# Early-fusion transformer block on eight cores: a longer matmul warm-up, GpSimd's share of image 1's Q and K, and split operands for image 4's down projection

## The chip, the cores and the metric

One Trainium2 chip, eight cores, one launch. Each core computes 4 of the 32 images alone; no core talks to another. The time is device microseconds of the slowest core. A core has the matmul engine PE (with its weight loads, PEld), the vector engine DVE, the scalar engine ACT, GpSimd (POOL) and SyncE (SP), which issues most DMAs. The engines run their own instruction streams and wait for each other by semaphores.

## The reference

Per image: 196 patches of 768 values are projected to 192 (a class token ahead of them), 128 text rows are appended, so that there are 325 tokens. Then one transformer block:

```python
h = concat(embed(x), txt)                                  # (325, 192)
q, k, v = heads of layernorm(h) @ qkv_w                    # 12 heads of 16
q, k = rotary(rms_norm(q)), rotary(rms_norm(k))
h = h + softmax(causal(0.12 * q @ k.T)) @ v @ c_proj_w.T
n = layernorm(h)
ffn(e) = (silu(n @ gate[e]) * (n @ up[e])) @ down[e]       # e = 0 shared, 1 to 3 routed, inner size 384
out = h + ffn(0) + sum over e = 1..3 of weight[e] * ffn(e) # top 2 of 3, by a sigmoid router
```

## The kernel before

Images are counted from 1 in this text and from 0 in the code (`b`). Tokens stand in three tiles of 128, 128 and 70 rows (tiles 1, 2, 3; `t` = 0, 1, 2 in the code); transposed, an image has 326 columns. All matmuls go through `mm` (L528), the transposes of the normalized rows through `turned` (L532), those of Q and K through `qk_tile` (L852). A product that has to be exact is either a plain float32 matmul, which the profile shows as two records, or a sum of rounded products: an operand is split into a high part (rounded to `fp32r` by an ACT copy) and a low part (operand minus high part, by DVE or POOL), and each product of parts is one record.

The order of the work is written out by hand for each engine. A start handles image 1 alone and overlaps it with the loading of weights; then `turns` runs four turns, in which image i's feed-forward part (FFN) stands beside image i+1's attention and image i+2's Q, K and V. The last turn has only image 4's FFN.

**The start.** SP loads the embedding weights with image 1's columns in two halves, constants, text, the projection weights (`w_rows`) and then the columns of images 2 and 3. PE multiplies ones by ones (`WARM_COLS`, 512 and 256 columns) while it waits, embeds image 1 as each half lands (`embed_halves`, 24 records), runs `LOAD_STEPS` = 4 more filler matmuls, embeds image 2's first tile, and turns image 1's normalized rows (`norm1_turn(0)`) when DVE has made the moments, POOL the inverse root (L1350 to L1356) and ACT the scaled rows (L1100). Q, K and V of image 1 follow. For Q and K, DVE multiplies by the rotation's cosines and sines (`rotate`), sums squares (L1539), takes eight Newton steps for the inverse root (`rms_step`, L1557 to L1566), adds the rotation's products (`rotate_add`, L1548), adds image 3's embedding to its bias (`first_sum(2)`, L1497), scales the three tiles (`rms_scale`, L1578), and makes the low parts (`low_part`, L1584) of the high parts that ACT copies. PE turns each tile as its low part is there (`first_groups`), with `keep_warm` filling gaps (7 and 3 matmuls of 512 columns). Only then come image 2's projections and image 1's scores; the scores of pairs 3 and later need Q and K doubled by DMAs, and POOL issues those for Q (L447) after ACT's and DVE's copies (`keep_q`, `keep_upper_q`).

In the later turns POOL already does such work for images 3 and 4: `rotate` of two tiles, `rotate_add` (L1374) and `pool_low_part` (L1382).

**The last turn.** For each of 12 units (four FFNs of three 128-row chunks) PE makes the gate and the up product, ACT the tanh of the gate (L1108), and DVE the product h in two instructions (L1461, L1468); PE starts unit k when h of unit k - 3 is there. POOL has nothing to do. Then PE runs the down projections FFN by FFN (`down`): per tile three chunks of a float32 matmul of 192 columns, h being the stationary operand. DVE adds each result to the output (`sum_up`, L1484 for FFN 0, L1487 for the others) with the router's weight, which its `route_pick` steps make in between; SP stores two tiles, then the last.

Lines that say more than a sentence, of the last turn on PE:

```python
for t in range(TILES):
    down(0, t, b3, A)
pe.wait_ge(h_ready.sem, h_ready.at(b3, UNITS))
down(1, 0, b3, A)
down(1, 1, b3, A)
...
pe.wait_ge(summed.sem, summed.at(b3, 2))
down(3, 0, b3, A)
```

Of the kernel before, what the change touches and what calls it, by code (L numbers as in the profile page):

```python
# [92 lines left out]
WARM_BANK, WARM_COLS = (7, 2, 4), [512, 256]  # L93
LOAD_STEPS, WARM_STEPS = 4, [7, 2, 3, 5, 2]
# [4 lines left out]
FIRST_SCORE_UNIT = 3  # L99
EARLY_SCORES, EARLY_BANK = 2, [4, 6]  # L100
# [6 lines left out]
START_EMBED_BANK, START_XT_BANK, START_YT_BANK = [EMBED_BANK, 4, 5, 7], [XT_BANK, 4], 0  # L107
# [61 lines left out]
def build(nc, first, x_cols, txt, w_rows, w_ffn, w_down, constants, out):  # L169
    with ExitStack() as ctx:  # L170
# [95 lines left out]
        s_first_divided = ctx.enter_context(nc.semaphore("first_heads_divided"))  # L266
        s_hidden = ctx.enter_context(nc.semaphore("hidden_made"))
# [52 lines left out]
        early_low = signal("low_parts_of_later_images", TILES - 1)  # L320
        last_low = signal("last_low_part_of_later_images", 1)
# [32 lines left out]
        def accumulator(e, t, b, A=True):  # L354

            a, c = outer(b + 1)
            bank = ((PROJ_BANK, XT_BANK, YT_BANK, PROJ_BANK) if A else (a, c, PROJ_BANK, a))[e]
            return ps[0:TILE_COLS[t], bank + t // 2, (t % 2) * DIM:(t % 2 + 1) * DIM]

# [165 lines left out]
        def _(pe):  # L525
# [383 lines left out]

            def turn(i, D, L, A, F):  # L910
# [33 lines left out]
                else:  # L944
                    for t in range(TILES):
                        down(0, t, b3, A)
                    pe.wait_ge(h_ready.sem, h_ready.at(b3, UNITS))
# [140 lines left out]
        def _(act):  # L1088
# [218 lines left out]
            act.wait_ge(qk_lo.sem, qk_lo.at(0, TILES))  # L1307
# [23 lines left out]
        def _(pool):  # L1331
# [53 lines left out]

            def turn(i, D, L, A, F):
                if A and i > 1:
# [66 lines left out]
        def _(dve):  # L1454
# [16 lines left out]
            def sum_up(n, b, A=True):  # L1471
# [17 lines left out]
                last.then_inc(summed.sem, 1)  # L1489

# [90 lines left out]
            def low_part(t, b):  # L1581
# [3 lines left out]
                                ALU.subtract).then_inc(qk_lo.sem if b < 2 else last_low.sem, 1)  # L1585
# [113 lines left out]

            def turn(i, D, L, A, F):  # L1700
# [34 lines left out]
                if F:  # L1735
                    sum_up(0, b3, A)
                    sum_up(1, b3, A)
# [23 lines left out]
                for n in range(2, 4):  # L1761
                    sum_up(n, b3, A)
                if L:
                    low_part(TILES - 1, b1)
                for n in range(4, 6):
                    sum_up(n, b3, A)
# [3 lines left out]
                if not L:  # L1770
                    sum_up(6, b3, A)
# [69 lines left out]
            for t in range(TILES):  # L1841
                low_part(t, 0)
# [34 lines left out]
            sum_up(7, BATCH - 1, False)  # L1877
# [62 lines left out]
```

## Time and profile before

| what | value |
|---|---|
| median of 3 runs (lowest, highest) | 242.05 us (240.31, 242.65) |
| the profiled execution: its own time | 241.88 us |
| its span, slowest core (core 7) | 239.8 us |
| spans of the eight cores | 236.2 to 239.8 us |
| PE busy, share of the span | 227.4 us, 95% |
| DVE busy | 160.5 us, 67% |
| ACT busy | 122.9 us, 51% |
| POOL busy | 80.7 us, 34% |

The profile is of one execution, and its engine rows are of the slowest core. A span runs from the first to the last instruction of a core; the execution's own time is 2.1 us longer. Matmuls are pipelined, so that the length of one record overlaps the next; what one costs is read from the distance of starts, or from the time of many divided by their count.

### The profile page before, as it was taken

To read this page: it belongs to the slowest core of one execution; us is meant where nothing else is said; L and a number is where in the kernel's file an instruction comes from. 1 tells how busy PE (TensorE), PEld (TensorE's weight loads), DVE (VectorE), ACT (ScalarE), POOL (GpSimd) and SP (SyncE) were. 2 spreads that over 40 slices of the span, in tenths; PEclk is the share of its full clock that TensorE was granted. 3 is DMA by queue.
4 is the path that set the end of the run, shared out by engine and by line. 5 is a ranking of instruction groups with operands and counts; after the bars stand their busy time and mean duration, and the time that the engine had idled before them with its cause. 6 is when DMAs were issued, how large, how long until landed. Compare 5 with 4: busy or idle time off the path is not lost.

```text
span 239.8 us, 4601 instructions; the slowest of 8 cores (236.2 to 239.8 us)
## 1 busy us (share of the span) xinstructions
PE 227.4 (95%) x1757; PEld 202.1 (84%) x1757; DVE 160.5 (67%) x445; ACT 122.9 (51%) x253; POOL 80.7 (34%) x129
## 2 busy tenths in 40 slices
PE   4799999989999999999999999999999999999994
PEld 1768979869898887999978879999888798999994
DVE  6047999948659864799855548898555466566752
ACT  2034969766738874543857844547666313232200
POOL 7020207013947740263395511633755102000000
PEclk9999999999999999999999999999999999999999
DMA  6999604101550000000340000002400000100001
GB/s 135 292 317 308 238 1 127 44 3 33 137 198 0 0 3 1 3 0 0 92 120 0 4 0 4 0 0 88 123 0 3 3 0 0 46 0 0 3 0 42
DMA packets 7029, 14.18 MB, mean 59 GB/s; under 512 B 1484, under 2 KB 4832, under 8 KB 6880
## 3 DMA queue, kind: packets, MB, share of 16 engines
q1 hardware_dynamic: 5984, 11.89, 15.8%
q0 software_dynamic: 1024, 2.00, 3.5%
q8 instruction: 14, 0.23, 0.4%
q14 instruction: 7, 0.06, 0.1%
HBM read 8.89 MB, written 1.00 MB: 41 GB/s over the span
## 4 chain that ended last, share of the span: by engine, by line
PE 78%; DVE 7%; ACT 6%; DMA 4%; issue 2%; POOL 1%; POOLq 0%; DVEq 0%; ACTq 0%
PE ps L528 73%; PE ps L532 4%; DMA once<-in_first 3%; DMA qt_up<-qt_up 2%; ACT probs L1120 1%; ACT wide L1100 1%; DVE qk_split L1584 1%; PE ps L852 1%; ACT qt_up L1091 1%; ACT qt L1091 1%; DVE stats L1504 1%; POOL rstd L1352 1%; DVE rotated L1578 1%; ACT once L1108 1%; ACT wf L1091 1%
## 5 line engine op out<-in xcount | busy, mean ns | idle before, releaser
L528 PE MATMUL ps<-xt,wf 128*128 128x326 f32 (+1 forms) x480 | 81.6, 326 | 1.1 <-ACT qt_up L1091 0.7
L528 PEld LDWEIGHTS ps<-xt,wf 128*128 128x128 f32 (+1 forms) x480 | 68.8, 188 | 7.7 <-issue 4.2
L528 PE MATMUL ps<-w_down_s,ht 128*128 128x192 f32 (+1 forms) x288 | 49.6, 328 | 0.0
L528 PEld LDWEIGHTS ps<-w_down_s,ht 128*128 128x128 f32 (+1 forms) x288 | 44.3, 174 | 1.8
L1461 DVE SCALAR_TENSOR_TENSOR once<-once,ps 128x326 f32<-128x326 f32 x48 | 23.6, 492 | 30.9 <-ACT once L1108 30.8
L1120 ACT ACTIVATE probs<-ps 128x792 f32<-128x792 f32 (+1 forms) x48 | 31.4, 668 | 15.3 <-PE ps L528 14.9
L1108 ACT ACTIVATE once<-ps 128x326 f32<-128x326 f32 x48 | 21.2, 442 | 26.2 <-PE ps L528 26.0
L1468 DVE TENSOR_TENSOR ht<-once,ps 128x326 f32<-128x326 f32 x48 | 23.8, 495 | 1.6
L1344 POOL TENSOR_TENSOR probs<-probs,const 128x512 f32<-128x512 f32 x17 | 20.2, 1190 | 11.2 <-ACT probs L1120 11.1
L1100 ACT ACTIVATE wide<-h,rstd 128x192 f32<-128x192 f32 (+1 forms) x30 | 14.4, 520 | 11.2 <-POOL rstd L1356 11.2
L528 PE MATMUL ps<-qt,kt 128*128 128x198 f32 (+4 forms) x72 | 16.9, 272 | 1.3 <-ACT probs L1120 0.8
L447 POOL DMA_DIRECT2D qt<-qt x16 | 8.9, 557 | 26.9 <-ACT qt_up L1091 25.8
L1487 DVE SCALAR_TENSOR_TENSOR o<-ps,route,o 128x192 f32<-128x192 f32 (+1 forms) x36 | 13.0, 407 | 5.3 <-PE ps L528 5.3
L528 PE MATMUL ps<-qt_up,kt 128*128 128x198 f32 (+4 forms) x72 | 16.4, 265 | 0.0
L528 PE MATMUL ps<-probs,v_ones 128*32 128x326 f32 (+2 forms) x288 | 14.1, 334 | 0.0
L528 PE MATMUL ps<-wa_hi,xt 128*128 128x288 f32 (+1 forms) x48 | 13.9, 305 | 0.1
L528 PEld LDWEIGHTS ps<-qt,kt 128*128 128x128 f32 (+3 forms) x72 | 11.6, 171 | 2.4 <-ACT probs L1120 1.5
L1350 POOL TENSOR_TENSOR rstd<-mean_var,power 128x3 f32<-128x3 f32 x8 | 1.6, 198 | 35.9 <-DVE mean_var L1509 35.8
L528 PE MATMUL ps<-once 128*128 128x192 f32 (+1 forms) x48 | 11.0, 385 | 2.4 <-DMA once<-in_first 2.4
L528 PEld LDWEIGHTS ps<-probs,v_ones 128*32 128x32 f32 (+1 forms) x288 | 8.0, 109 | 5.8 <-issue 1.1
L1091 ACT ACTIVATE rotated<-ps 128x384 f32<-128x384 f32 (+1 forms) x16 | 7.6, 476 | 10.0 <-PE ps L528 10.0
L528 PEld LDWEIGHTS ps<-once 128*128 128x128 f32 (+1 forms) x48 | 8.7, 199 | 3.9 <-issue 3.1
(137 smaller groups left out, 380.7 us busy)
## 6 DMA issues: line engine op xcount, KB each, us to landing
ht<-in_w_ffn SPq DMA_DIRECT2D x2, 768.0 KB, 10.2
raw_apart<-in_w_ffn SPq DMA_DIRECT2D x2, 768.0 KB, 14.1
kt<-kt SPq DMA_DIRECT2D x16, 81.5 KB, 2.6
probs<-in_x_cols SPq DMA_DIRECT2D x2, 591.0 KB, 9.4
once<-in_first SPq DMA_DIRECT2D x2, 583.5 KB, 7.2
w_down_s<-in_w_down SPq DMA_DIRECT2D x1, 1152.0 KB, 7.2
probs<-in_w_rows SPq DMA_DIRECT2D x1, 772.0 KB, 8.1
out<-o SPq DMA_DIRECT2D x4, 192.0 KB
```

The costliest lines, as they stand in the source:

```text
L447: queue.dma_start(f32(q[row + 1 - kept:row + H:2, pairs, :]), f32(q[row + kept:row + H:2, pairs, :])).then_inc(done, 16)
L528: return nc.tensor.matmul(dst, lhs, rhs, start=first, stop=last)
L532: return nc.tensor.transpose(dst, src, ident[0:n, 0:n])
L852: return nc.tensor.transpose(ps[:, bank, tile_cols(t)].bitcast(F32R), x, ident_r[0:c, 0:c])
L1091: return nc.scalar.activation(dst, src, ACT.Copy)
L1100: return nc.scalar.activation(dst, src, ACT.Identity, bias=coef[:, 3, t:t + 1], scale=coef[:, 0, t:t + 1])
L1108: nc.scalar.activation(tanh_g[:, k % 2, :], ps[:, unit_banks(k, b)[0], 0:COLS], ACT.Tanh, scale=0.5).then_inc(tanh_done.sem, 1)
L1120: nc.scalar.activation(dst, src, ACT.Exp, scale=ATTN_SCALE / ROOT_GAIN ** 2).then_inc(exp_done.sem, 1)
L1344: nc.gpsimd.tensor_tensor(d, d, shaped(causal[:], [[0, 2], [0, 2], [1, P]]), ALU.mult).then_inc(masked.sem, 1)
L1461: v.scalar_tensor_tensor(out=gated[:, k % 2, :], in0=tanh_g[:, k % 2, :], scalar=1.0, in1=ps[:, unit_banks(k, b)[0], 0:COLS], op0=ALU.add, ...
L1468: v.tensor_tensor(ht[:, k, :], gated[:, k % 2, :], ps[:, unit_banks(k, b)[1], 0:COLS], ALU.mult).then_inc(h_ready.sem, 1)
L1487: last = v.scalar_tensor_tensor(out=o[0:c, t, :], in0=d, scalar=route[0:c, 6, t, e - 1:e], in1=o[0:c, t, :], op0=ALU.mult, op1=ALU.add)
```

## The change

The constants: three warm-up matmuls of 512 columns instead of one of 512 and one of 256, 5 filler matmuls instead of 7, another bank for image 2's transposes. In the start, POOL makes the rotation adds and the low parts of tiles 1 and 2 of image 1, DVE that of tile 3; image 3's `first_sum` stands behind the scalings; PE turns image 2's rows before the filler matmuls and waits for image 3's sum later. In the last turn ACT copies the high parts of h and of the down weights, POOL makes the low parts, into buffers that nothing else uses by then, and PE multiplies, for FFNs 0 to 2, tiles 1 and 2: high h with high and low weights side by side (384 columns), low h with high weights (192); for tile 3 of all four FFNs: three products of 192 columns; for FFN 3, tiles 1 and 2: the float32 product as before. DVE sums both halves of the 384 columns.

```diff
-WARM_BANK, WARM_COLS = (7, 2, 4), [512, 256]
-LOAD_STEPS, WARM_STEPS = 4, [7, 2, 3, 5, 2]
+WARM_BANK, WARM_COLS = (7, 2, 4), [512, 512, 512]
+LOAD_STEPS, WARM_STEPS = 4, [5, 2, 3, 5, 2]
+W_LAST_UNITS = UNITS // 3
+LAST_BANK = (6, 4, 2)
+W_LAST_BEHIND = {1: 0, 3: 1, 5: 2}
-START_EMBED_BANK, START_XT_BANK, START_YT_BANK = [EMBED_BANK, 4, 5, 7], [XT_BANK, 4], 0
+START_EMBED_BANK, START_XT_BANK, START_YT_BANK = [EMBED_BANK, 4, 5, 7], [XT_BANK, 0], 0
...
+        def last_accumulator(e, t):
+            c = TILE_COLS[t]
+            if t == TILES - 1:
+                return ps[0:c, e % 2, 0:DIM]
+            if e == FFNS - 1:
+                return ps[0:c, LAST_BANK[0], t * DIM:(t + 1) * DIM]
+            return ps[0:c, LAST_BANK[e] + t, 0:2 * DIM]
...
             def first_groups(b, bank):
                 for t in range(TILES):
-                    if b < 2:
-                        pe.wait_ge(qk_lo.sem, qk_lo.at(b, t + 1))
+                    if b == 1:
+                        pe.wait_ge(qk_lo.sem, qk_lo.at(0, t + 1))
                     elif t < TILES - 1:
-                        pe.wait_ge(early_low.sem, early_low.at(b - 2, t + 1))
+                        pe.wait_ge(early_low.sem, early_low.at(max(b - 1, 0), t + 1))
                     else:
-                        pe.wait_ge(last_low.sem, last_low.at(b - 2, 1))
+                        pe.wait_ge(last_low.sem, last_low.at(max(b - 1, 0), 1))
...
+            def last_down(e, t):
+                b, cols, acc = BATCH - 1, tile_cols(t), last_accumulator(e, t)
+                if t == 0:
+                    pe.wait_ge(h_ready.sem, h_ready.at(b, min(UNITS, UNITS - 2 + e)))
+                    pe.wait_ge(s_h_last_high, CHUNKS * (e + 1))
+                    pe.wait_ge(s_h_last_low, CHUNKS * (e + 1))
+                    pe.wait_ge(s_w_last_low, 3)
+                if e == FFNS - 1 or e == 2 and t == TILES - 1:
+                    pe.wait_ge(summed.sem, summed.at(b, 4 if e == FFNS - 1 and t == TILES - 1 else 2))
+                for c in range(CHUNKS):
+                    u, first, last = CHUNKS * e + c, c == 0, c == CHUNKS - 1
+                    if t == TILES - 1:
+                        mm(acc, h_last(u, 0)[:, cols], w_last(u, 0), first, False)
+                        mm(acc, h_last(u, 0)[:, cols], w_last(u, 1), False, False)
+                        done = mm(acc, h_last(u, 1)[:, cols], w_last(u, 0), False, last)
+                    elif e == FFNS - 1:
+                        done = mm(acc, ht[:, u, cols], w_down_s[:, u, :], first, last)
+                    else:
+                        mm(acc, h_last(u, 0)[:, cols], w_last_both(u), first, False)
+                        done = mm(acc[:, 0:DIM], h_last(u, 1)[:, cols], w_last(u, 0), False, last)
+                if t:
+                    done.then_inc(down_done.sem, 1)
...
+            norm1_turn(1, False, START_XT_BANK[1])
             pe.wait_ge(h0_ready.sem, h0_ready.at(1, 2))
             keep_warm(0, WARM_BANK[2])
-            pe.wait_ge(h0_ready.sem, h0_ready.at(2, 2))
-            norm1_turn(1, False, START_XT_BANK[1])
...
+            pe.wait_ge(h0_ready.sem, h0_ready.at(2, 2))
             project_qkv(1, 1, False, START_QKV_BANK[1])
...
+            def last_h_high(k):
+                act.wait_ge(h_ready.sem, h_ready.at(BATCH - 1, k + 1))
+                copy(h_last(k, 0), ht[:, k, :]).then_inc(s_h_last_high, 1)
+            def last_w_high(j):
+                copy(w_last_piece(j, 0), w_down_s[:, j * W_LAST_UNITS:(j + 1) * W_LAST_UNITS, :]).then_inc(s_w_last_high, 1)
...
+                    if not A and k >= 2:
+                        last_h_high(k - 2)
+                    if not A and k in W_LAST_BEHIND:
+                        last_w_high(W_LAST_BEHIND[k])
...
+                if not A:
+                    for k in range(UNITS - 2, UNITS):
+                        last_h_high(k)
...
+            def last_h_low(k):
+                pool.wait_ge(s_h_last_high, k + 1)
+                nc.gpsimd.tensor_tensor(h_last(k, 1), ht[:, k, :], f32(h_last(k, 0)), ALU.subtract).then_inc(s_h_last_low, 1)
...
             def turn(i, D, L, A, F):
+                if not A:
+                    for k in range(UNITS):
+                        last_h_low(k)
+                        if k in W_LAST_BEHIND:
+                            last_w_low(W_LAST_BEHIND[k])
+                    return
...
             for b in range(2):
                 inverse_root(b, n1_moments, mean_var, rstd, n1_root, n1_ready)
+            rotate_add(0)
+            for t in range(TILES - 1):
+                pool_low_part(t, 0)
...
+            def last_sum(n):
...
+                tiles = ((0, 1), (2,))[n % 2]
+                halves = 2 if n % 2 == 0 and e < FFNS - 1 else 1
+                for half in range(halves):
+                    if half:
+                        dve.wait_ge(s_half_summed, e + 1)
+                    for t in tiles:
+                        c = TILE_COLS[t]
+                        d = last_accumulator(e, t)[:, half * DIM:(half + 1) * DIM]
+                        last = v.scalar_tensor_tensor(out=o[0:c, t, :], in0=d,
...
             start_rotate(0)
-            rotate_add(0)
+            for t in range(TILES):
+                rms_scale(t, 0)
             dve.wait_ge(s_txt[2], 64)
             first_sum(2)
-            for t in range(TILES):
-                rms_scale(t, 0)
-            for t in range(TILES):
-                low_part(t, 0)
+            low_part(TILES - 1, 0)
```

`last_w_low` is to `last_w_high` what `last_h_low` is to `last_h_high`; `w_last_piece` covers four units of weights (768 columns).

## Rows read from the trace of the kernel before

**Rows 1.** The page, part 4: the chain that ended last, by engine.
```profile
PE 78%; DVE 7%; ACT 6%; DMA 4%; issue 2%; POOL 1%; POOLq 0%; DVEq 0%; ACTq 0%
```
**Rows 2.** The core view: span and mean granted clock of a core.
```profile
core 5: 238.0 us, clock 0.999
...
core 7: 239.8 us, clock 1.000
```
**Rows 3.** PE to 14.5 us: image 1's embedding on cores 7 and 5, the warm-up's timeline.
```profile
L528 PE MATMUL ps<-once x24: 323/464/657, 7.3 to 13.2; 128*128 128x192 f32 x12, 128*69 128x192 f32 x12
...
L528 PE MATMUL ps<-once x24: 323/326/430, 7.5 to 11.5; 128*128 128x192 f32 x12, 128*69 128x192 f32 x12
...
1.94 2.93 PE L528 MATMUL ps<-v_ones 128*128 128x512 f32 x4 [1.94 <-POOL v_ones L1430]
```
**Rows 4.** Windows (PE, PEld, DVE, ACT busy, PEclk) and timeline of that embedding, core 7.
```profile
7.31:11.15 3.84, 3.84 (x12) 3.37 (x13) 0.00 (x0) 0.00 (x0) 1.00 0.97 304
...
11.28 2.20 PE L528 MATMUL ps<-once 128*128 128x192 f32 x12
```
**Rows 5.** The chain that ended last in order of time: start us, us, what.
```profile
19.36 0.76 PE ps L532 x6
...
30.60 0.61 DVE h L1497 x2
...
32.62 1.42 DVE qk_split L1584 x3
...
34.08 0.84 PE ps L852 x8
```
**Rows 6.** PE's timeline around image 4's last projection, and in the last turn.
```profile
196.13 0.28 PE L528 MATMUL ps<-wa_lo,yt 128*128 128x192 f32 x1
...
197.13 0.25 PE L528 MATMUL ps<-wa_hi,yt 128*70 128x192 f32 x1
...
197.57 0.49 PE L528 MATMUL ps<-w_down_s,ht 128*70 128x192 f32 x2
...
212.71 12.22 PE L528 MATMUL ps<-xt,wf 128*128 128x326 f32 x80
224.77 11.86 PE L528 MATMUL ps<-w_down_s,ht 128*128 128x192 f32 x72
```
**Rows 7.** DVE's timeline from 226 us to the end: the sums.
```profile
227.47 0.87 DVE L1484 SCALAR_TENSOR_TENSOR o<-ps,h 128x192 f32<-128x192 f32 x3
...
229.85 0.74 DVE L1487 SCALAR_TENSOR_TENSOR o<-ps,route,o 128x192 f32<-128x192 f32 x2 [0.81 <-PE ps L528]
...
236.67 0.41 DVE L1487 SCALAR_TENSOR_TENSOR o<-ps,route,o 70x192 f32<-70x192 f32 x1 [0.23 <-PE ps L528]
```
**Rows 8.** Image 2's columns: the issue in the timeline, the landing in the DMA view.
```profile
5.62 0.76 SPq L478 DMA_DIRECT2D probs<-in_x_cols  x1
...
probs<-in_x_cols SPq DMA_DIRECT2D x1, 591.0 KB, 9.8
```
**Rows 9.** DVE and POOL beside each other (timeline), and two lines over all turns.
```profile
105.82 1.54 POOL L1374 TENSOR_TENSOR rotated<-rotated,crossed 128x288 f32<-128x288 f32 x2
...
105.99 0.67 DVE L1557 TENSOR_SCALAR rms<-rms 128x72 int32<-128x72 int32 x1
106.70 0.76 DVE L1559 TENSOR_TENSOR rms<-rms 128x72 f32<-128x72 f32 x1
...
L1557 DVE TENSOR_SCALAR rms<-rms x4: 198/436/674, 27.9 to 154.7; 128x72 int32<-128x72 int32 x4
...
L1382 POOL TENSOR_TENSOR qk_split<-rotated,qk_split x4: 1015/1046/1084, 110.5 to 160.2; 128x384 fp32r<-128x384 f32 x4
```
**Rows 10.** POOL's timeline: the doubling of later Q pairs.
```profile
39.50 0.55 POOL L447 DMA_DIRECT2D qt<-qt  x1 [1.15 <-DVE qt_up L1778]
```
**Rows 11.** POOL's 768-column subtraction, and ACT's timeline in the last turn.
```profile
L1412 POOL TENSOR_TENSOR wf<-ht,wf x1: 1854/1854/1854, 64.9 to 64.9; 128x768 fp32r<-128x768 f32 x1
...
210.46 0.45 ACT L1108 ACTIVATE once<-ps 128x326 f32<-128x326 f32 x1 [1.05 <-PE ps L528]
```

More of the change, by code:

```diff
@@ L266, in build @@
         s_first_divided = ctx.enter_context(nc.semaphore("first_heads_divided"))
+        s_w_last_high = ctx.enter_context(nc.semaphore("last_down_weights_high"))
+        s_w_last_low = ctx.enter_context(nc.semaphore("last_down_weights_low"))
+        s_h_last_high = ctx.enter_context(nc.semaphore("last_h_high"))
+        s_h_last_low = ctx.enter_context(nc.semaphore("last_h_low"))
+        s_half_summed = ctx.enter_context(nc.semaphore("last_halves_summed"))
         s_hidden = ctx.enter_context(nc.semaphore("hidden_made"))
@@ L358, in accumulator, with flat, w_last, w_last_both @@
             return ps[0:TILE_COLS[t], bank + t // 2, (t % 2) * DIM:(t % 2 + 1) * DIM]
+        def flat(tile, at, n):
+            return shaped(tile[:], [[1, n]], at)
+        def w_last(u, part):
+            return flat((kt, qt, qt_up)[u // W_LAST_UNITS], u % W_LAST_UNITS * 2 * DIM + part * DIM, DIM)
+        def w_last_both(u):
+            return flat((kt, qt, qt_up)[u // W_LAST_UNITS], u % W_LAST_UNITS * 2 * DIM, 2 * DIM)
+        def w_last_piece(j, part):
+            return shaped((kt, qt, qt_up)[j][:], [[2 * DIM, W_LAST_UNITS], [1, DIM]], part * DIM)
+        def h_last(u, part):
+            n = part * UNITS + u
+            for tile, at, count in ((qk_split, 0, 7), (xt, 0, 4), (yt, 0, 4), (wa_hi, 0, 2), (wa_lo, 0, 2), (wb, 0, 2),
+                                    (kt, (PAIRS - 1) * COLS, 1), (qt, (PAIRS - 1) * COLS, 1), (qt_up, (PAIRS - 1) * COLS, 1)):
+                if n < count:
+                    return flat(tile, at + n * COLS, COLS)
+                n -= count
+        def last_accumulator(e, t):
[5 more added lines that the diff above has]
+            return ps[0:c, LAST_BANK[e] + t, 0:2 * DIM]
         def y_wide(b):
@@ L944, in turn @@
                 else:
-                    for t in range(TILES):
-                        down(0, t, b3, A)
-                    pe.wait_ge(h_ready.sem, h_ready.at(b3, UNITS))
+                    for e in range(FFNS):
+                        for t in range(TILES):
+                            last_down(e, t)
+                    return
                 if A:
@@ L1306, in _ @@
                 start_keep_q(g, 0)
-            act.wait_ge(qk_lo.sem, qk_lo.at(0, TILES))
+            act.wait_ge(early_low.sem, early_low.at(0, TILES - 1))
+            act.wait_ge(last_low.sem, last_low.at(0, 1))
             for t in range(TILES):
@@ L1489, in sum_up @@
                 last.then_inc(summed.sem, 1)
+            def last_sum(n):
+                b, e = BATCH - 1, n // 2
+                dve.wait_ge(down_done.sem, down_done.at(b, n + 1))
+                if n == 0:
+                    dve.wait_ge(stored.sem, stored.at(b - 1, 32))
+                if n == 2:
+                    dve.wait_ge(pick_chain.sem, pick_chain.at(b, 7))
+                if e:
+                    dve.wait_ge(summed.sem, summed.at(b, n - 1))
+                tiles = ((0, 1), (2,))[n % 2]
[7 more added lines that the diff above has]
+                        last = v.scalar_tensor_tensor(out=o[0:c, t, :], in0=d,
+                                                      scalar=route[0:c, 6, t, e - 1:e] if e else 0.5,
+                                                      in1=o[0:c, t, :] if e or half else h1[0:c, t, :],
+                                                      op0=ALU.mult, op1=ALU.add)
+                    last.then_inc(s_half_summed if half < halves - 1 else summed.sem, 1)
             def first_sum(b):
@@ L1697, in route_pick, with add_up @@
                 last.then_inc(pick_chain.sem, 1)
+            def add_up(n, b, A):
+                if A:
+                    sum_up(n, b)
+                else:
+                    last_sum(n)
             def turn(i, D, L, A, F):
@@ L1735, in turn @@
                 if F:
-                    sum_up(0, b3, A)
-                    sum_up(1, b3, A)
+                    for n in range(2):
+                        add_up(n, b3, A)
                 if A:
@@ L1770, in turn @@
                 if not L:
[L1771 removed]
+                    add_up(6, b3, A)
             def keep_upper_q(g):
@@ L1835, in _ @@
             start_rotate(0)
-            rotate_add(0)
+            for t in range(TILES):
+                rms_scale(t, 0)
             dve.wait_ge(s_txt[2], 64)
             first_sum(2)
-            for t in range(TILES):
-                rms_scale(t, 0)
-            for t in range(TILES):
-                low_part(t, 0)
+            low_part(TILES - 1, 0)
             for h in range(2):
```

17 lines of the change are left out of this document (11 added, 6 removed).

## Prediction

> **What bounds the kernel now.** I read the chain of waits first: the matmul engine PE holds 78% of it [rows 1], so a part of the change counts only where it shortens PE's own stream or something PE waits for. The core view came second. The metric is the slowest of eight cores; here that is core 7 with 239.8 us, while core 5 has 238.0 [rows 2]. From there I went to three places of core 7's timeline: the start (to 20 us), the preparation of image 1 (26 to 44 us), and what follows the last gate and up product (from 224.8 us).
>
> At the start the two cores differ in one thing. Both get the first half of image 1's columns (the reader's image 1 is the code's image 0) at about 7.3 us, after PE had warmed up on 4 matmul records and sat idle for 2.4 us. On core 7 the first 12 of the 24 embedding records take 3.84 us, 0.32 us each, and the next 12 take 2.20 us, 0.165 each. The granted clock stands at 1.00 in that window too, but the spacing is that of the lower of PE's two levels, 1.2 GHz, and then that of 2.4 GHz. Core 5 runs all 24 at the fast spacing: first start 7.5, last 11.5 us [rows 3, 4]. Everything behind follows by dependence: moments, root, normalization, PE's transposes at 19.36 [rows 5].
>
> In the preparation of image 1's Q and K the vector engine DVE is the path: Newton steps, two rotation adds, image 3's embedding sum (30.60, 0.61), three scalings (to 32.62), three low parts (1.42), and then PE's last transposes of the first groups at 34.08 [rows 5].
>
> At the end PE runs the down projections of the last image in one piece, 72 records in 11.86 us, and DVE waits for it: the last add starts when PE ends and takes 0.41 [rows 6, 7].
>
> **The sum's base.** The profiled execution took 241.88 us with a span of 239.8, so 2.1 us lie around it; the median of the three runs shown is 242.05. I change 241.88; it stands 0.17 below that median.
>
> **Part 1, the warm-up of three 512-column matmuls.** Before: 4 records in 2.93 us [rows 3]; two of 512 columns and two of 256, so a 512-column record takes about 0.85 at the slow level, and six take 5.1. PE then works from 1.94 to at most 7.1 us without a gap and meets core 7's data at 7.3. I take it that the embedding runs at the fast spacing throughout, as on core 5: 24 x 0.165 = 4.0, end 11.4 instead of 13.5 [rows 4], 2.1 us earlier. Not all of it arrives. The four filler matmuls behind it (8 records of 0.43) reach to 14.8, and image 2's columns, issued at 5.62, land 9.8 later, at 15.4 [rows 8]. PE then embeds their first tile (12 records, 2.0) and turns image 1 at 17.5 where it did so at 19.36 [rows 5]: 1.8 us gained. Core 5, which had the fast spacing already, keeps its 238.0 and becomes the slowest: 239.8 - 238.0 is 1.8 as well [rows 2]. I take -1.8. The bounds: 0, if the rate rises no earlier, and -2.1. The longer warm-up may keep PE beyond the arrival of data on cores that get them sooner; core 5 shows that these have to lose before they matter.
>
> **Part 2, GpSimd's (POOL's) share.** DVE gives up the two rotation adds and two of three low parts, and image 3's sum moves behind the scalings. Taken alone, the scalings would start where the adds did, near 29.9 (30.60 less two adds), instead of 31.2, POOL's low parts would follow, and PE's 34.08 would become 33.3: -0.75. But the trace shows what the two engines do to each other. In the turn of image 3 the same two POOL adds run from 105.82 for 1.54 us (0.77 each), and DVE's first Newton step beside them takes 0.67 and the second 0.76, where the first takes 0.20 at the start, with POOL idle. Each ends just after the POOL add that it met [rows 9]. Now the adds move to exactly that place: DVE's last product ends just ahead of the Newton steps (its first start 27.9), so POOL runs from about 27.45 to 29.0, the first step ends at 28.3 instead of 28.1 and the second at 29.1 instead of 28.35. The Newton steps end 0.75 later, the scalings start at 30.7, only 0.5 earlier than the 31.2 of before. Then POOL's low part takes 1.05 against DVE's 0.47 [rows 5, 9], and there are two in a row. The first may start at 32.0, behind ScalarE's high part and DVE's third scaling, and ends at 33.05; the second ends at 34.1, or at 34.4 if DVE's own low part (tile 3) goes between them; if it goes behind, that one ends at 34.45. PE's last transposes start at 34.5 to 34.6: 0.45 late.
>
> The Trainium skill (SBUF — State Buffer, section "Who interferes with whom") says that a DVE instruction with two SBUF inputs and a GpSimd instruction that reads SBUF exclude each other for a whole instruction, and that the order of issue decides. The trace agrees for the Newton steps (0.67 for 0.20). By that rule DVE's low part goes between POOL's two; part 2 then costs 0.2, and by the other order 0.45.
>
> Some of the 0.45 is given back: DVE's copies of K and Q start at most 0.2 late in the better order, and the doubling of later Q pairs by POOL's DMA at 39.50 waits for DVE, not for PE [rows 10]; the scores behind wait for that DMA. So the loss is 0.2 to 0.45; I take +0.3, with -0.75 as the other end. Two filler matmuls fewer, the earlier transposes of image 2 and the moved wait for image 3's sum cost nothing: PE waits for the low parts meanwhile, 0.7 us idle. If that cover went, they would cost 0.7 of PE at most.
>
> **Part 3, the down projection with split operands.** The last turn gains 15 ScalarE copies and 15 POOL subtractions. ScalarE has 1.05 us idle in each unit of 1.49 [rows 11]; a copy of h costs about 0.45 like the tanh of the same shape, and three copies of weights at most 1.05; where both meet, one unit is up to 0.5 late and the next absorbs it, since PE needs h three units later. POOL's 768-column subtraction takes 1.85 [rows 11]; for 326 columns I interpolate 0.87 between 0.77 (288) and 1.05 (384) [rows 9]. POOL works 12 x 0.87 + 3 x 1.85 = 16.0 us from 211.4 on (third tanh and a copy). From its second part, near 213.5, five parts of h and three of the weights make 9.9, so the weights are ready near 223.4, before PE wants them at 224.8. The last low part of h, which can't start before DVE's last product and a copy (PE's last product ends at 224.9, a tanh of 0.45 and DVE's two products follow, then the copy: near 227), ends at 228.4 behind its two neighbours, four us before FFN 3 needs it.
>
> PE: in FFNs 0 to 2 and tiles 1 and 2, two records of 0.165 become one of 384 columns and one of 192. From neighbours: 192 columns take 0.111 (9 records from 196.13 to 197.13), 326 take 0.153 (80 in 12.22), so 384 take 0.176 by proportion. With 70-column weights 192 take 0.088 (5 from 197.13 to 197.57) [rows 6]; there 3 replace 2 x 0.163. Sum: 18 x 0.287 + 12 x 0.264 + 12 x 0.163 (FFN 3's two tiles as before) = 10.3 against 11.7: -1.45, so PE would end at 235.1.
>
> But DVE has to sum twice as much for those tiles, and here it meets POOL again. Its routing work just ahead of the first sum, mostly two-input instructions on SBUF, falls on POOL's last three subtractions (225.9, a copy after the last tanh, to 228.4). By the Newton steps it waits for each, so the first sum starts near 228.75 instead of 227.47 [rows 7]. From there: sums and routing of before 1.57 (the engine was done at 229.04, 0.81 before 229.85), four short adds instead of two, +0.6; then 2 x 0.74 + 0.1 + 0.41 = 2.0 for each of FFNs 1 and 2, then 0.74 and 0.41: 228.75 + 2.2 + 4.0 + 1.2 = 236.15, against 237.08. DVE ends the kernel now, and 0.9 is gained. I take -0.9; the bounds are -1.45 (no blocking: PE ends at 235.1 and the last add follows) and -0.5 (each later sum 0.06 slower still).
>
> **Sum.** 241.88 - 1.8 + 0.3 - 0.9 = 239.5 us.
>
> **Rivals.** (a) No blocking: DVE and POOL run side by side, as DVE's products with PSUM operands do. Then 241.88 - 1.8 - 0.75 - 1.45 = 237.9. For it: only two Newton steps a turn show the stall, and POOL's instructions are short. Against: these are the very instructions. (b) The rate doesn't rise earlier. PE was busy for 2.93 us once and still ran slow at 7.3 on core 7. Then 241.88 + 0.3 - 0.9 = 241.3. Against: core 5, after the same warm-up, was fast. (c) Slower: POOL's operand parts come too late. PE may not start an FFN before POOL's parts are there, and POOL may suffer from DVE what DVE suffers from POOL. At 1.5 times the 16.0 us the last part ends at 211.4 + 24 = 235.4; FFN 3's 2.75 and the last add 0.45 follow, 238.6, which eats parts 1 and 2. At 1.7 times it is 238.6, the end 241.8, and the time 241.88 - 1.5 + 4.7 = 245.1. Against: in that stretch DVE works on PSUM operands.
>
> **How the numbers follow.** Forecast 0.54, (a) 0.26, (b) 0.16, (c) 0.04. The forecast's own range is 238.7 to 240.3 (part 2 and 3 by their bounds). 237.2 to 241.3 takes in most of (a) and (b) and leaves out (c) and tails. One per cent, about what a measurement of this kernel can tell from no change, is 239.6: (a) and some 0.55 of the forecast lie below, 0.56; (c) is slower, 0.04; the rest is 0.40.
>
> **What would show it.** Part 1: 24 embedding records at 0.165 on every core, PE's first turn near 17.5. Part 2: DVE's first two Newton steps at 0.4 to 0.8 instead of 0.2; PE's last first-group transposes 0.4 late by part 2 alone. Part 3: 84 records in about 10.3, routing drawn out past 228, DVE without gaps to the end. Steps at 0.2, or PE waiting in front of an FFN, would make me wrong.

## The result, and the profile after

The changed kernel took 255.68 us (median of 4 executions, 255.11 to 255.80), the kernel before 242.35 beside it (240.31 to 267.94): a ratio of 1.0592, 95% interval 1.0537 to 1.0647. It came out slower, where 239.5 was forecast. To read that number one has to know that in all four executions of the changed kernel two or three pairs of cores had a mean granted clock of 0.88, that the ratio compares them with executions of the kernel before without such a drop, and that the ratios further down are taken over undisturbed executions of both kernels (4 of 12 for e18). The same kernel, repeated in two later groups, came out at 240.70 and 240.45 us, 0.9954 and 0.9935 of the kernel before.

The core view of the traced execution comes first here (span and mean granted clock of a core; it answers to [rows 2]):

```profile
core 1: 238.1 us, clock 0.992
core 2: 252.8 us, clock 0.881
core 3: 253.7 us, clock 0.881
core 4: 252.8 us, clock 0.880
core 5: 253.4 us, clock 0.880
...
core 7: 236.5 us, clock 1.000
```

Four cores are 15 us longer than the other four, which ran the same instructions and would have made the kernel faster. No wait explains that: on the page's chain of core 3, PE's share has gone up ([rows 1]), and the page's slices (the span in 40 parts, tenths) show PE as full as ever at a lower clock:

```profile
PE   6899989999999999999999999999999999999994
...
PEclk9988888888888888888888888889999999999999
...
PE 84%; DMA 5%; ACT 4%; DVE 3%; issue 2%; POOL 2%; SPq 0%; DVEq 0%; ACTq 0%; POOLq 0%
```

The windows of core 3 (us, PE busy, granted clock, DMA share, GB/s) give the stretch:

```profile
6.00:11.90 5.90, 5.25 (x28) 1.00 0.93 284
11.95:172.40 160.45, 158.16 (x1139) 0.81 0.20 61
172.50:250.00 77.50, 76.62 (x600) 1.00 0.07 21
```

What 0.81 costs is read from PE's timeline of core 3 (the first two lines) and core 7 (the last two), the same work in the same turns:

```profile
131.11 1.63 PE L570 MATMUL ps<-xt,wf 128*128 128x326 f32 x8
...
156.92 2.60 PE L570 MATMUL ps<-w_down_s,ht 128*128 128x192 f32 x12
...
119.32 1.47 PE L570 MATMUL ps<-xt,wf 128*128 128x326 f32 x8
...
142.03 2.16 PE L570 MATMUL ps<-w_down_s,ht 128*128 128x192 f32 x12
```

The plain float32 products take 1.20 times as long, the gate and up products only 1.11 times. If all of PE's time went by the clock, 160.45 us at 0.81 would have lost some 30 us; the spans lost some 16.

The cores that kept their clock show the steps of the prediction. From core 7's timeline, start and preparation (start us, us, engine, line, what), then the last turn; the lines answer to [rows 3 to 7, 9]. A time in brackets is idle time of the engine just before, and what ended it:

```profile
1.94 5.49 PE L570 MATMUL ps<-v_ones 128*128 128x512 f32 x6 [1.94 <-POOL v_ones L1536]
7.22 4.50 PE L570 MATMUL ps<-once 128*128 128x192 f32 x24
...
17.61 0.76 PE L574 MATMUL ps<-const,wide 128*128 128x128 f32 x6 [0.50 <-ACT wide L1159]
...
25.75 1.56 POOL L1461 TENSOR_TENSOR rotated<-rotated,crossed 128x288 f32<-128x288 f32 x2 [1.42 <-DVE rotated L1665]
...
26.13 0.48 DVE L1691 TENSOR_SCALAR rms<-rms 128x72 int32<-128x72 int32 x1
26.65 0.76 DVE L1693 TENSOR_TENSOR rms<-rms 128x72 f32<-128x72 f32 x1
...
28.24 0.23 DVE L1693 TENSOR_TENSOR rms<-rms 128x72 f32<-128x72 f32 x1
...
30.40 2.37 POOL L1469 TENSOR_TENSOR qk_split<-rotated,qk_split 128x384 fp32r<-128x384 f32 x2 [3.09 <-ACT qk_split L1159]
...
31.53 0.37 PE L894 MATMUL ps<-ident_r,qk_split 128*128 128x128 f32 x2 [0.88 <-POOL qk_split L1469]
...
32.82 1.00 PE L894 MATMUL ps<-ident_r,qk_split 128*128 128x128 f32 x10 [0.92 <-POOL qk_split L1469]
...
33.66 0.39 PE L570 MATMUL ps<-wa_hi,xt 128*128 128x288 f32 x1
...
210.62 12.22 PE L570 MATMUL ps<-xt,wf 128*128 128x326 f32 x80
222.69 0.34 PE L570 MATMUL ps<-kt,qk_split 128*128 128x384 f32 x1
222.86 0.25 PE L570 MATMUL ps<-kt,yt 128*128 128x192 f32 x1
...
224.84 0.43 DVE L1813 TENSOR_TENSOR route<-route 128x3 f32<-128x3 f32 x1
...
225.22 0.76 POOL L1476 TENSOR_TENSOR qt_up<-ht,yt 128x326 fp32r<-128x326 f32 x1
...
225.27 0.73 DVE L1815 TENSOR_TENSOR route<-route 128x3 f32<-128x3 f32 x1
...
226.33 0.61 DVE L1619 SCALAR_TENSOR_TENSOR o<-ps,h 128x192 f32<-128x192 f32 x2
...
228.65 3.59 DVE L1619 SCALAR_TENSOR_TENSOR o<-ps,route,o 128x192 f32<-128x192 f32 x10
232.40 1.21 DVE L1619 SCALAR_TENSOR_TENSOR o<-ps,route,o 128x192 f32<-128x192 f32 x3 [0.16 <-PE ps L570]
```

The embedding runs all 24 records in 4.50 us without a gap. The two Newton steps beside POOL's adds take 0.48 and 0.76. PE then waits twice for POOL's low parts, 0.88 and 0.92, and begins image 2's projections at 33.66. At the end the last gate and up product is done at 222.84 and DVE's last add at 233.61: 10.77 us, where it was 237.08 - 224.93 = 12.15 [rows 6, 7].

### The profile page after: what moved, and what is told of

It is laid out like the page before. It is cut to its first block, busy times and chain, and to the rows that moved or that the text cites. A ratio compares the mean times of both kernels' runs of the same rounds, so it can differ in the third digit from the quotient of the medians.

```text
span 253.7 us, 4670 instructions; the slowest of 8 cores (236.5 to 253.7 us)
## 1 busy us (share of the span) xinstructions
PE 244.6 (96%) x1769; PEld 216.9 (85%) x1769; DVE 163.7 (65%) x447; ACT 129.6 (51%) x268; POOL 100.6 (40%) x148
## 4 chain that ended last, share of the span: by engine, by line
PE 84%; DMA 5%; ACT 4%; DVE 3%; issue 2%; POOL 2%; SPq 0%; DVEq 0%; ACTq 0%; POOLq 0%
PE ps L570 77%; PE ps L574 5%; DMA once<-in_first 3%; DMA qt_up<-qt_up 2%; PE ps L894 1%; ACT qt_up L1159 1%; ACT qt L1159 1%; POOL qk_split L1469 1%; ACT wide L1168 1%; ACT once L1176 1%; DVE rms L1693 0%; DVE stats L1638 0%; POOL rstd L1439 0%; ACT wf L1159 0%; POOL qt L489 0%
## 5 line engine op out<-in xcount | busy, mean ns | idle before, releaser
L570 PE MATMUL ps<-xt,wf 128*128 128x326 f32 (+1 forms) x480 | 86.1, 340 | 0.7 <-ACT qt_up L1159 0.3
L570 PEld LDWEIGHTS ps<-xt,wf 128*128 128x128 f32 (+1 forms) x480 | 73.0, 203 | 7.3 <-issue 4.2
L570 PE MATMUL ps<-w_down_s,ht 128*128 128x192 f32 (+1 forms) x228 | 44.1, 352 | 0.0
L570 PEld LDWEIGHTS ps<-w_down_s,ht 128*128 128x128 f32 (+1 forms) x228 | 38.6, 190 | 1.8
L570 PE MATMUL ps<-qt_up,kt 128*128 128x198 f32 (+5 forms) x73 | 17.8, 282 | 0.0
L570 PE MATMUL ps<-probs,v_ones 128*32 128x326 f32 (+2 forms) x288 | 15.9, 368 | 0.0
L570 PE MATMUL ps<-wa_hi,xt 128*128 128x288 f32 (+1 forms) x48 | 15.3, 331 | 0.0
L570 PEld LDWEIGHTS ps<-qt_up,kt 128*128 128x128 f32 (+3 forms) x73 | 13.2, 191 | 0.0
L1450 POOL TENSOR_TENSOR crossed<-rotated,const 128x192 f32<-128x192 f32 x4 | 2.4, 595 | 26.3 <-ACT rotated L1159 26.3
L1159 ACT ACTIVATE xt<-ps 128x326 fp32r<-128x326 f32 x16 | 6.2, 439 | 12.2 <-PE ps L574 12.2
```

The source lines that it names most:

```text
L570: return nc.tensor.matmul(dst, lhs, rhs, start=first, stop=last)
L1159: return nc.scalar.activation(dst, src, ACT.Copy)
```

## The experiments

"Drop" means here: a pair of cores or more at a mean granted clock below 0.95. The kernels of a group ran on one chip with the kernel before beside them; groups 2 and 6 shared one chip, groups 4 and 5 another, and the chip of the first comparison is not recorded. Times are medians of all executions, those with a drop included; letters such as K or L are theories that the expectations name.

| group | kernel | us | ratio, 95% interval | executions with a drop |
|---|---|---|---|---|
| 1 | changed kernel, first comparison | 255.68 | 1.0592 [1.0537, 1.0647] | 4 of 4 |
| 2 | e1, long warm-up alone | 256.43 | none | 3 of 4 |
| 2 | e2, all but the warm-up | 241.88 | 1.0006 [0.9976, 1.0037] | 0 of 10 |
| 2 | e3, GpSimd's share alone | 243.27 | 1.0049 [1.0021, 1.0077] | 0 of 10 |
| 2 | e4, down projection alone | 241.02 | 0.9963 [0.9934, 0.9992] | 0 of 10 |
| 3 | e5, two 512s | 241.47 | 0.9972 [0.9945, 1.0000] | 0 of 10 |
| 3 | e6, long warm-up, ones embedded | 240.24 | 0.9939 [0.9912, 0.9966] | 0 of 9 |
| 3 | e7, long warm-up, no fillers | 242.70 | 1.0032 [1.0008, 1.0056] | 0 of 10 |
| 3 | e8, four 512s | 242.05 | 0.9996 [0.9956, 1.0037] | 1 of 10 |
| 4 | e9, changed kernel | 240.70 | 0.9954 [0.9935, 0.9972] | 0 of 12 |
| 4 | e10, warm-up and down projection | 239.09 | 0.9887 [0.9856, 0.9918] | 0 of 5 |
| 4 | e11, changed, ones embedded | 240.69 | 0.9962 [0.9943, 0.9980] | 1 of 12 |
| 4 | e12, two 512s, down projection | 240.37 | 0.9948 [0.9918, 0.9979] | 0 of 12 |
| 5 | e13, changed kernel | 240.45 | 0.9935 [0.9914, 0.9955] | 0 of 12 |
| 5 | e14, changed, ones embedded | 240.60 | 0.9942 [0.9916, 0.9968] | 0 of 8 |
| 5 | e15, changed, real fillers | 240.43 | 0.9940 [0.9918, 0.9962] | 0 of 11 |
| 5 | e16, changed, pauses filled | 239.60 | 0.9891 [0.9855, 0.9927] | 1 of 6 |
| 6 | e17, five 512s, down projection | 245.77 | none | 0 of 6 |
| 6 | e18, the same, ones embedded | 244.00 | 0.9949 [0.9908, 0.9990] | 1 of 12 |

The kernel before dropped in 12 of its 128 executions (by group 1 of 4, 4 of 25, 0 of 30, 3 of 29, 2 of 23, 2 of 17; the one of group 1 is told by its 267.94 us). The drops are not all alike. In eight of these 12 (group 1's by its time alone) all four cores of one die stand at 0.81 to 0.87 and the time is 267 to 271 us; two have a pair at 0.87 and 260 us; only the two of group 6 have the pair at 0.88 and the 255 to 257 us that e1, e8, e16 and the changed kernel of group 1 show whenever they drop.

**The parts alone (group 2).** e1 is the kernel before with the first line, e2 the changed kernel without it; e3 and e4 are the changed kernel with the old warm-up and with part 2 or part 3 only.

```diff
-WARM_BANK, WARM_COLS = (7, 2, 4), [512, 256]
+WARM_BANK, WARM_COLS = (7, 2, 4), [512, 512, 512]
```

> Part 1 alone: the kernel before with three warm-up matmuls of 512 columns. Theory A (the warm-up brings all cores to the upper level together, and the granted clock then falls to 0.81 on two or more pairs of cores at 11 to 12 us): most executions at 256 to 258 us, with four or more cores at a mean clock of 0.88 and a span 15 us above the others. Rival B (the fall belongs to parts 2 or 3, or to the chip and not to the change): all cores at 1.00, and 240.2 us, 1.8 under the kernel before, as the prediction's first term said.

> Parts 2 and 3 without part 1: the changed kernel with the old warm-up of 512 and 256 columns. Theory A: the clock stays at 1.00 from the embedding on; 242.05 + 0.3 - 1.4 = 240.9 us, up to 242.3 if on the slowest core PE's wait for the low parts lets the clock fall to the lower level for 3.4 us, as it did on cores 1 and 6 of the changed kernel. Rival B: 255 us again, with cores at 0.88.

> Part 2 alone: POOL's rotation adds and low parts for image 1, with 5 filler matmuls. Blocking theory: the first two Newton steps take 0.5 and 0.75 us, PE's last first-group transposes come 0.7 us later after the projections' start than the 12.3 of before, and the time is 0.3 us above the kernel before; where PE's wait lets the clock fall for 3.4 us, 1.6 above. Rival (no blocking on the path): 0.75 under the kernel before.

> Part 3 alone: the last down projection with split operands. Theory: DVE's last add ends 10.8 us after PE's last gate and up product, 12.15 before, on every core; 240.6 us, 1.4 under the kernel before. Rival (the summing of both halves binds DVE, as predicted): 0.9 under it.

The drop came with the warm-up here: in three of e1's four executions, with cores 2 and 3 at 0.88 and spans near 254, and in none of the thirty of e2 to e4. (The four drops of the kernel before in this group are of the kind with a whole die.) e1's one execution without a drop took 240.27, 1.7 under the 241.99 of the kernel before: the term of part 1, without the clock. Part 2 alone costs 1.3 us, part 3 alone gains 1.0.

**What about the warm-up brings the drop (group 3).** e5 and e8 change the list of columns only; e6 and e7 are e1 with one edit each:

```diff
+ones = v_ones[:].rearrange("p a t h s -> p (a t h s)")
...
-last = mm(ps[0:n, EMBED_BANK + t, 0:DIM], x_part(0, i, slice(t * P, t * P + n)),
-          w_tok_part(i), i == 0, i == KT - 1)
+last = mm(ps[0:n, EMBED_BANK + t, 0:DIM], ones[:, 0:n],
+          ones[:, 0:DIM], i == 0, i == KT - 1)
...
-LOAD_STEPS, WARM_STEPS = 4, [7, 2, 3, 5, 2]
+LOAD_STEPS, WARM_STEPS = 0, [7, 2, 3, 5, 2]
```

> The kernel before with a warm-up of two 512-column matmuls (4 records instead of 4 with half the columns in two of them). Theory L (what lowers the clock to 0.81 on pairs of cores is the embedding of real data, run at the full rate on all cores in the same few microseconds): the cores still reach the upper level by about 5.5 us, the embedding runs at 0.165 us a record on every core, and some executions show a pair of cores at a mean clock near 0.88 with spans near 253, median 254 to 257. Rival W (the amount of warm-up work itself): two thirds of the work, fewer or no such executions, median 240 to 242. Rival C (the cores' rise to the upper level within 2 to 3 us of each other, whatever they multiply): as L.

> The kernel before with a warm-up of three 512-column matmuls; image 1's patch embedding multiplies ones by ones in place of columns and weights (24 records of the same shapes, waiting for the same loads), so image 1's values differ from the reference. Theory L: no pair of cores at 0.81, mean clocks 0.99 to 1.00 on all cores in every execution, median 240 to 241.5. Rivals W and C: as the longer warm-up alone, most executions with pairs at a mean clock of 0.88 and a median of 255 to 257.

> The kernel before with a warm-up of three 512-column matmuls and without the four filler matmuls (ones by ones) behind image 1's embedding. Theory L: fillers of ones hardly load the array, so their absence changes nothing in the drop to 0.81: median 254 to 257, drop at 11 to 12 us. Rival W (work of any kind in the first 15 us): fewer or no drops, and then 240 to 242.

> The kernel before with a warm-up of four 512-column matmuls: at the upper level they last until about 8 us, beyond the arrival of image 1's first columns, so every core starts its embedding at the same moment, near 8.0, at the full rate. Theory L: the embeddings coincide better still, drops in all or nearly all executions, on more pairs than with three; median 254 to 258. Rival W: the same or more drops. A rival D (the drop needs a pause of PE ahead of the embedding): none, 240.5 to 242.

On this chip next to nothing dropped, four 512s included, so L, W, C and D are not told apart, and the chip became a suspect. Three things were measured all the same. Two 512s give 0.28% here, with an interval that ends at none. e6, whose embedding has the same records as e1's, took 240.24 over nine executions, again 1.7 under the kernel before beside it (241.91). And the fillers behind the embedding earn their place: without them every core of the traced execution has a lower mean clock (0.984 to 0.993), 73 of the 80 cores of all ten executions are at 0.993 or less, and the kernel is slower than before.

**The changed kernel again (groups 4 and 5).** e9 and e13 are the changed kernel; e10 leaves out part 2; e11 and e14 have e6's edit; e12 is the kernel before with part 3 and `[512, 512]`; e15 puts image 1's columns into the fillers.

> The changed kernel itself, once more and beside the others of this group on one chip, since the kernel before showed four drops in 25 executions beside the first group and none in 30 beside the second. If the drop belongs to the kernel alone (theory K): pairs of cores at a mean clock of 0.88 in all executions, median 255 to 256. If it takes the kernel and a chip that is near its limit (theory H): a share of executions between none and all; those without a drop at 240.5 to 242 (the slowest core has PE's first turn at 17.5 to 18, +0.7 to +1.6 of part 2, -1.39 of part 3).

> The changed kernel without part 2 (the warm-up of three 512-column matmuls and the split down projection). Without a drop: 240.3 (the longer warm-up's undisturbed execution) less 1.0 to 1.4, so 238.9 to 239.4; with a drop 254 to 256. Both theories expect drops at about the same share as in the changed kernel; a lower share would mean that part 2 has a hand in them.

> The changed kernel with image 1's embedding multiplying ones by ones in place of columns and weights (image 1's values differ from the reference). Theory L (real data at the full rate on all cores at once trips it): no drop where the changed kernel shows some, 239.5 to 241.5. Rival C (the cores' rise to the upper level, whatever they multiply): drops at the same share as the changed kernel.

> The kernel before with a warm-up of two 512-column matmuls and the split down projection. Two such matmuls alone showed no drop in ten executions and 0.997; the down projection alone 0.996. Expected: no drop or at most one, 240.2 to 240.8, ratio 0.993 to 0.995. If drops depend on how much warm-up there is, fewer here than with three.

> The changed kernel a third time, as the yardstick of this group. Theory H (the drop to 0.81 takes the longer warm-up and a chip near its limit): on this chip either drops in a good share of the executions, at 254 to 257, or none and 240.2 to 241.1 as in the group before. Theory K (the kernel alone decides) has been contradicted by twelve executions without a drop; it would need all executions at 255 here.

> The changed kernel with image 1's embedding multiplying ones by ones (image 1's values differ from the reference), beside the changed kernel on the same chip. If that one drops pairs of cores for some 160 us: theory L (the embedding's real data at the full rate on all cores trips it) expects none here; rival C (the rise of the clock on all cores at 5 to 8 us, whatever they multiply) expects them at the same share. If the changed kernel shows none, neither is tested. Median without a drop 240.3 to 241.

```diff
-    mm(ps[:, WARM_BANK[0], 0:512], ones[:, 0:P], ones[:, 0:512], True, True)
+    mm(ps[:, WARM_BANK[0], 0:512], halves[:, 1, 0:P], halves[:, 1, 0:512], True, True)
```

> The changed kernel with its four filler matmuls behind image 1's embedding multiplying image 1's columns in place of ones by ones: same records, real data for 1.7 us more at the full rate. Theory L: drops at least as often as in the changed kernel, and some even where that one has none. Rival C: the same share as the changed kernel. Without drops 240.2 to 241.1.

Theory K (the kernel alone decides) is refuted: 24 executions of the changed kernel without a drop, 0.5% and 0.65% faster than the kernel before. e10 was the fastest of all, as expected: without part 2, 239.09. As e9 and e13 didn't drop, e11, e14 and e15 don't decide between L and C. e11 dropped once without real data in the embedding, but that was a whole die at 0.82 to 0.86 and 264.98 us, the kind that the kernel before shows, so it says little about the pairs at 0.88.

**What GpSimd's share costs (group 5).** In the traced execution of e9 five cores have a mean clock of 0.992 or 0.993. The cores 0 and 6 of e9:

```profile
core 0: 236.5 us, clock 1.000
...
core 6: 238.5 us, clock 0.993
```

Core 1 of e9, PE's timeline, then its windows (busy time of PE, PEld, DVE, ACT, POOL; granted clock; DMA):

```profile
28.40 2.07 PE L570 MATMUL ps<-wa_hi 128*128 128x512 f32 x8
31.32 0.37 PE L894 MATMUL ps<-ident_r,qk_split 128*128 128x128 f32 x2 [0.85 <-POOL qk_split L1469]
32.60 1.26 PE L894 MATMUL ps<-ident_r,qk_split 128*128 128x128 f32 x10 [0.91 <-POOL qk_split L1469]
```
```profile
30.40:33.00 2.60, 0.83 (x8) 0.62 (x7) 2.00 (x5) 1.24 (x4) 2.15 (x2) 1.00 0.00 0
33.03:36.40 3.37, 3.37 (x19) 3.35 (x18) 2.43 (x3) 2.13 (x3) 1.61 (x3) 0.50 0.12 38
36.50:40.00 3.50, 3.50 (x29) 3.42 (x28) 2.97 (x4) 3.07 (x8) 1.31 (x4) 1.00 0.32 99
```

PE waits for POOL's two low parts, is busy 0.83 of 2.60 us, and goes on at half clock, at 0.50, through image 2's projections. Such pauses don't always end so: core 7 of the first comparison had the same two (0.88 and 0.92, shown above), and its windows keep the full clock:

```profile
30.00:40.00 10.00, 8.20 (x66) 7.51 (x65) 9.07 (x17) 8.23 (x19) 6.50 (x10) 1.00 0.24 67
```

e16 fills the two pauses:

```diff
-LOAD_STEPS, WARM_STEPS = 4, [5, 2, 3, 5, 2]
+LOAD_STEPS, WARM_STEPS = 4, [5, 2, 6, 5, 2, 3]
...
     for t in range(TILES):
+        if b == 0 and t == 1:
+            keep_warm(5, QKV_BANK[2])
```

> The changed kernel with six more filler matmuls in PE's two pauses ahead of image 1's first groups (three ahead of the first tile's turns, three ahead of the second's), 0.23 us each. The pauses are 0.85 and 0.9 us, so nothing is pushed back. If the granted clock's fall to 0.50 for 3.41 us near 33 to 36 us (up to 1.6 us on the cores that have it) comes of the pauses, it goes on all cores: mean clocks 0.998 to 1.0, spans at most 237.5, median 239.2 to 239.7, against 240.7; part 2 then still costs its 0.3. If the fall has another cause, 240.7.

PE's timeline on core 1 of e16:

```profile
29.69 2.75 PE L570 MATMUL ps<-wa_hi 128*128 128x512 f32 x11
32.66 0.36 PE L894 MATMUL ps<-ident_r,qk_split 128*128 128x128 f32 x2 [0.21 <-POOL qk_split L1471]
32.86 0.93 PE L570 MATMUL ps<-wa_hi 128*128 128x512 f32 x3
33.97 1.01 PE L894 MATMUL ps<-ident_r,qk_split 128*128 128x128 f32 x10 [0.17 <-POOL qk_split L1471]
```

The fillers leave 0.2 us idle, and all mean clocks of that execution are 0.998 or more. In e9 and e13 together 118 of 192 cores have a mean clock of 0.993 or less; in the five executions of e16 without a drop it is 1 of 40, in e10, which lacks part 2, 0 of 40. So the pauses bring the fall, on some six cores in ten. The median of those five executions is 239.32 (239.60 counts the one with a drop), 1.1 under e13's 240.45 in the same group. Part 2 costs 1.6 us in the changed kernel (e9's 240.70 against e10's 239.09); with the pauses filled 0.2 to 0.5 of it is left (239.32 against 239.09 across two groups, or 1.6 less 1.1).

**More warm-up (group 6).** e10 with `[512] * 5`, and the same with e6's edit:

> The changed kernel without part 2 and with a warm-up of five 512-column matmuls: PE works past the arrival of image 1's columns on every core, so that the embedding of real data begins at the full rate everywhere, near 8 to 9 us. Theory L: drops of pairs of cores to a mean clock of 0.88 (253 to 257) in more executions than with three matmuls, which showed none in five on one chip. Theory H alone: none, or a few, by the chip. Without a drop: 239.1 plus up to 0.9 for the embedding's later start, 239.1 to 240.0.

> The same with image 1's embedding multiplying ones by ones (image 1's values differ from the reference). Theory L: no drop of a pair. Rival C (the rise of the clock on all cores within a few us, whatever they multiply): drops at the same share as in the kernel beside it. Without a drop 239.1 to 240.0. If neither drops, the two are not told apart.

L is not borne out: no drop in six executions of e17, on the chip on which e1 had three in four; and the kernel before dropped twice in 17 there, the pair of cores 6 and 7 at 0.882, of e1's kind. What came instead I had not expected. In five of e17's executions one core or more is 4 to 11 us longer than the rest, at a mean clock of 0.963 to 0.986. Core 0, PE's timeline and windows:

```profile
41.46 0.35 PE L570 MATMUL ps<-hidden,ident_r 128*128 128x128 f32 x2
43.96 0.45 PE L570 MATMUL ps<-qt,kt 128*128 128x326 f32 x1 [2.14 <-DMA qt_up<-qt_up]
```
```profile
41.90:44.00 2.10, 0.04 (x1) 1.00 0.12 39
44.20:57.70 13.50, 13.50 (x96) 0.50 0.00 0
58.00:70.00 12.00, 11.16 (x105) 1.00 0.12 34
```

PE waits 2.14 us for the doubled Q, and half clock for 13.5 us follows. e18 has such cores as well, so it doesn't take the embedding's real data, and with four 512s (e8) three of ten executions have one, at 0.972 to 0.986. Why PE has to wait so long for that DMA with five matmuls is open.

## Why the prediction was wrong, point by point

**The sum's base** failed, for the first comparison. It rests on one execution whose cores all stood at 0.999 or 1.000 [rows 2], and neither a term nor a rival lets the clock of whole cores change. The traced execution of the first comparison had 0.81 for 160 us on four cores, worth 16 us, nine times the largest term of the sum, and the other three have pairs at the same mean clocks. By the Trainium skill (TensorE: Matmul & The Clock Gate, section "Seeing it yourself") a peak-current limit takes a whole die to 13/16 of the clock, 1.95 GHz, and holds it while the load lasts. That was a rival that I didn't weigh. The trace agrees with the level and differs in the rest: cores 2 to 5 belong to both dies, two of each, and at 172.4 us the clock came back under the same load. A whole die at 0.81 to 0.87 is seen only in drops of the kernel before and of e11, of which no trace was kept.

**Does the change bring the drop?** Not shown. Longer warm-ups with the real embedding (three 512s or more) dropped in 9 of 80 executions, always by pairs at 0.88; the kernel before did so in 2 of 128, and its other ten drops are of the other kinds. That speaks for the warm-up, as does e1 beside e2 to e4. But 7 of the 9 fell into the eight executions of groups 1 and 2, and outside these it is 2 of 72; shorter warm-ups (e2 to e5, e12) show none in 52. What decides is open: neither the kernel (K), nor the chip alone (e1 against e17), nor the embedding's data alone (L) explains all of it. So 1.0592 is the price of a drop, not of the three parts; without one the change is worth 0.5% to 0.65%, and the forecast of 239.5 is still missed, by 1.2 us (e9) and 0.95 (e13), nearly all of it in part 2.

**Part 1** (-1.8): right in size where no drop intervenes, e1 -1.7 (one execution), e6 -1.7, e10 against e4 -1.9 (239.09 and 241.02, in two groups). PE's first turn was put at 17.5, behind image 2's columns and their embedding. On core 7 of the first comparison it came at 17.61 by another path, which is luck: PE was through with that tile and waited 0.50 for ACT's scaled rows. Core 7 of e10 took the path that was forecast, waiting 0.90 for the columns:

```profile
15.64 2.19 PE L570 MATMUL ps<-once,probs 128*128 128x192 f32 x12 [0.90 <-DMA probs<-in_x_cols]
17.68 0.73 PE L574 MATMUL ps<-const,wide 128*128 128x128 f32 x6
```

One figure doesn't follow from its row: 2.93 us for the worth of three 512-column records is 0.98 each, not 0.85. Six took 5.49 us instead of 5.1, which cost nothing, as the embedding began at 7.22.

**Part 2** (+0.3): the schedule was right, and the step that failed is the one that costs PE's idle time at nothing ("PE waits for the low parts meanwhile, 0.7 us idle"): the pauses cost PE its clock, 1.1 us of the 1.6 that part 2 costs in the changed kernel (1.3 alone, e3). What is left of it, 0.2 to 0.5, agrees with the forecast's 0.2 to 0.45. The Newton steps took 0.48 and 0.76, and from PE's first turn to image 2's projections it is 33.66 - 17.61 = 16.05 us on core 7, where before it was 34.98 - 19.36 = 15.62 [rows 5]: 0.43 later, and 0.45 was forecast. The line of before:

```profile
34.98 1.57 PE ps L528 x10
```

The rule cited there from the Trainium skill (SBUF — State Buffer, section "Who interferes with whom") is borne out by the second of the two steps, which has two inputs in SBUF (0.76, where L1693 takes 0.23 with POOL idle). The first has one input, in both kernels, and was held as well; so the 0.67 for 0.20 that the prediction gives as the rule's case is not one of two inputs.

**Part 3** (-0.9): too cautious by half a microsecond, and the step "DVE ends the kernel now" failed. Of DVE's routing only two steps met POOL (0.43 and 0.73 us), and the first sum began 3.5 after PE's last product (226.33 - 222.84) instead of 3.8; the ten adds took 3.59, where 4.0 was forecast for FFNs 1 and 2, and then DVE waited for PE, 0.16 idle. Core 7 gains 12.15 - 10.77 = 1.38, near the bound of -1.45. The slowest core's time gained 1.0 alone (e4) and 1.2 with the warm-up (240.27 to 239.09, in two groups); that it is less than 1.38 may come of the cores' different starts, which is not shown.

The terms as measured alone, -1.7, +1.3 and -1.0 on 241.99, give 240.6; the three together (e9, in another group) took 240.70. Forecast (a), no blocking, fell by the Newton steps, (b) by the embedding's spacing, and (c), POOL late, by PE's timeline: PE runs on from 222.84 without a wait.

## What to carry to other kernels

Read spans and granted clocks of all cores before any chain of waits: where some cores are 15 us longer at 0.88 and the others faster than before, repeat the run, elsewhere too, before a part of the change is blamed. A pause of PE is free only if the clock survives it: fill it with matmuls that nobody reads, as e16 did for a gain of 1.1 us, and don't lengthen a warm-up beyond what the next data need (with five 512s, five of six executions had cores 4 to 11 us longer than the rest). Of the versions tried, e10, the change without GpSimd's share, beats both kernels: 0.9887, interval 0.9856 to 0.9918; e16, with the share and its pauses filled, is level with it (0.9891).

## What the runs showed of the hardware that was not expected

There are two kinds of drop. In the changed kernel and in e1, e8 and e16 it hits cores in pairs (0 and 1, 2 and 3, ...) at a mean clock of 0.88; in the traced execution it begins near 12 us, stands at 0.81 for 160 us and ends by itself. In most drops of the kernel before it is the four cores of a die, at 0.81 to 0.87. At 0.81, gate and up products take 1.11 times as long and plain float32 products 1.20, where the clock's own ratio is 1.23. Two pauses of PE of 0.9 us each were followed by 3.4 us at 0.50 on core 1 of e9, and by none on core 7 of the first comparison; one of 2.1 us was followed by 13.5 us at 0.50 (e17, core 0).
